# Perceiver block with a top-2 expert layer: four 32-row expert blocks a tile, gating moved into the drain of the attention, a second scatter, and bias rows by SyncE

## Chip, core and metric

One core of one Trainium2 chip. The metric is the device time of one execution in microseconds (us), lower is better. "The time before" is the median of 3 runs; the profile shows one further execution.

## The reference, cut to what matters

```
x = x + cross_attention(layernorm(x), ctx)     # x: 16 x 64 x 256, 16 heads of 16
x = x + bitlinear_attention(layernorm(x))      # weights ternary, activations int8-like
x = x + ffn(layernorm(x)):
    xn    = layernorm(x) * gamma + beta
    probs = softmax(xn @ gate_w)               # 8 experts
    w, idx = top_k(probs, 2); w = w / sum(w)
    for each expert e:  out_e = gelu(xn @ w1[e] + b1[e]) @ w2[e] + b2[e]   # 256 -> 1024 -> 256
    out = sum over the two chosen experts of w * out_e, + x
```

All is float32 outside the integers of the second attention. There are 1024 tokens, so 2048 pairs of a token and an expert.

## The kernel before, in words

**Engines and order.** Each engine has its program written out by hand in `program`, and semaphores order them. The 1024 rows of x are 8 row tiles of 128 in `x_sb`. The attention runs 16 items (8 "cross", 8 "own") through `step(i)` of every engine, software pipelined; i goes from 0 to 17, `LAST` is 16, and the steps 16 and 17 only drain. An own item u leaves its quantised output in `own_out_ints` (DVE, L1146 to L1167), which needs an inverse root from GpSimd (`inverse_root`, L380). PE transposes it (`own_out_transposes`), ACT copies it (`own_out`), PE multiplies (L768), and DVE adds it to the residual (`own_residual`, L1171) and takes the moments of the third layer norm. GpSimd's `third_root` makes their inverse roots.

**Gating.** After the last item, `expert_norms` (DVE, L1252 and L1259) makes the normed rows of two tiles at a time, PE's `logits` transposes them (L599) and multiplies with `gate_sb` (L880), and ACT copies the transposes and the rows. Then DVE works alone on small arrays: softmax, first and second best (L1282 to L1288), `oh_bf` (L1291); PE ranks each choice within its expert (L894 to L899); DVE turns ranks into slots (L1298 to L1325), makes one-hot tables (`tile_eq` L1329, sixteen `place_oh` L1334) and the expert of each block (L1339 to L1350). PE inverts the table of slots (L908), and DVE writes `source_i` and `target_i`. `link` makes each small operation wait for the one ahead of it. SP stores the normed rows with their weights to DRAM (`rows`, L357) and the residual base to the output (L359).

**Expert loop.** Slots are grouped in blocks of `BLOCK` = 64, each block of one expert, `LANES` = 2 blocks a tile of 128 rows, `TILES` = 20 tiles. For tile j, GpSimd gathers the rows (`gather`, L543), the rows of b1 and b2 (`hidden_bias` L550, `out_bias` L556) and scatters the result with an add into the output (L584, each waiting for the landing of the one before). PE's `two_tiles` runs, in order, `hidden(j)` (8 transposes), `rows_transposed(j+2)`, `up(j+1)`, `down(j)`. In `up` (L936, L939) and `down` (L959, L962) block 0 reads the expert's weights in place and block 1 reads a copy; the two blocks use columns 0 to 63 and 64 to 127 of the array. The copies are made by `lane_weights`: two 128x1024 copies a tile on DVE into `w1_lane` (L1373) and two on ACT into `w2_lane`. Each engine reads the number of the expert with `value_load` (L929, L953, L1370, L1622). DVE's loop for tile j is `hidden(j+1)` (bias add, L1365), `lane_weights(j+2)`, `rows_transposed(j+2)` (L1379), `weighted(j)` (L1396, L1399), `keep_weight(j+2)` (L1386, L1389). ACT's is `lane_weights(j)`, `gelus(j)` (L1617). `w1_lane` and `w2_lane` are single buffers: a half of one is written when `up` or `down` of the tile before has used that half.

Of the kernel before, what the change touches and what calls it, by code (L numbers as in the profile page):

```python
# [8 lines left out]
ACT = mybir.ActivationFunctionType  # L9
# [6 lines left out]
P = 128  # L16
# [11 lines left out]
BLOCK = 64  # L28
# [24 lines left out]
STEPS = ADD_AT[-1] + 1  # L53

# [78 lines left out]
def program(nc, x, ctx_in, xWq, xbq, xWk, xbk, xWv, xbv, xWo, xbo, awq, awk, awv, awo,  # L133
# [4 lines left out]
    with ExitStack() as stack:  # L138
# [9 lines left out]

        w1_sb = sb("w1_sb", [P, E, KC, FF])
# [8 lines left out]
        wtern = sb("wtern", [P, 4, KC, D], BF16)  # L158
# [4 lines left out]
        bo_row = sb("bo_row", [P, D])  # L163
        g_row = sb("g_row", [P, 4, D])
        gamma_row = sb("gamma_row", [P, D])
        beta_row = sb("beta_row", [P, D])
# [8 lines left out]
        neg_half = sb("neg_half", [P, 2, T])  # L175
        warm = sb("warm", [P, 1])
# [12 lines left out]
        xn = sb("xn", [P, D])  # L189
        own_xn = xr[:, 6, 0:D]  # L190
        bv_wide = own_xn.rearrange("p (k m) -> p k m", k=KC)
        xcT = sb("xcT", [P, 4 * P])
        qT = sb("qT", [P, KC, P])
        kT = xr[:, 5, 0:D].rearrange("p (k m) -> p k m", k=KC)
        kb = sb("kb", [P, KC, 2, P])
        v_bd = sb("v_bd", [P, 2, 2, PAIRS, VW])
# [7 lines left out]
        o_sb = sb("o_sb", [P, D])  # L204
        own_o = sb("own_o", [P, D])
        oT = sb("oT", [P, KC, P])
        bias_rows = oT[0:3 * KC, 0, :]
        z = sb("z", [P, 3, D])
        zi = sb("zi", [P, 3, D], BF16)
        ziT = sb("ziT", [P, 3, KC, P], BF16)  # L210
# [4 lines left out]
        osq = sb("osq", [P, D])  # L215
        base_f = sb("base_f", [P, 2, T])
        centred = (osq[:], z[:, 2])
        small = sb("small", [P, 2, 8])
        oi = sb("oi", [P, D], BF16)
        oiT = sb("oiT", [P, KC, P], BF16)  # L220
# [14 lines left out]
        w1_lane = xr[:].rearrange("p t r -> p (t r)")[:, 0:KC * FF].rearrange("p (k f) -> p k f", k=KC)  # L235
        w2_lane = x_sb[:].rearrange("p t d -> p (t d)").rearrange("p (c d) -> p c d", d=D)
        gp = reuse(T, E)
        gp2 = reuse(T, E)
# [5 lines left out]
        slots = reuse(T, E)  # L244
        slot_f = reuse(2, T)
        slot_i = sb("slot_i", [P, 2, T], I32)
        cnt = reuse(4, E)
        cnt_i = sb("cnt_i", [P, 2, E], I32)
# [3 lines left out]
        def in_kb(n, first):  # L252
# [4 lines left out]
        block_cmp = in_kb(LANES * TILES, 0).rearrange("p (b j) e -> p b j e", j=TILES)  # L257
        block_f = reuse(LANES, TILES)
        slot_no = sb("slot_no", [P, TILES])
        slot_cmp = in_kb(TILES, LANES * TILES)  # L260
        slot_e = reuse(TILES)
        slot_e_i = sb("slot_e_i", [P, TILES], I32)
# [7 lines left out]
        place_no, token_1, beyond = sb("place_no", [P, P], F16), sb("token_1", [P, T], F16), sb("beyond", [P, 1])  # L270
# [4 lines left out]
        source_i, target_i = sb("source_i", [P, TILES], I32), sb("target_i", [P, TILES], I32)  # L275
# [24 lines left out]
        c_chain, g_pair, slot_tile_ready, tile_eq_ready = (  # L300
            sem(n) for n in ("c_chain", "g_pair", "slot_tile_ready", "tile_eq_ready"))
        g_chain, base_f_ready = sem("g_chain"), sem("base_f_ready")
# [6 lines left out]
        base_stored, rows_stored, slot_e_ready = (sem(n) for n in ("base_stored", "rows_stored", "slot_e_ready"))  # L309
# [8 lines left out]
        x_read, row_copied = sem("x_read"), sem("row_copied")  # L318
        picked_ready = sem("picked_ready")

        block = stack.enter_context(nc.Block())
        CONSTS, TABLES, HEADS_MADE = 17, 9 + LANES, 8
# [3 lines left out]
        def _(sp):  # L326
# [28 lines left out]
            sp.wait_ge(row_copied, T)  # L355
            sp.wait_ge(cw_ready, 1)
            sp.dma_start(rows.rearrange("(t p) r -> p t r", p=P), xr[:]).then_inc(rows_stored, 16)  # L357
            sp.wait_ge(base_ready, T)
            sp.dma_start(out_rows.rearrange("(t p) d -> p t d", p=P), x_sb[:]).then_inc(base_stored, 16)  # L359

            sp.wait_ge(base_stored, 16)
            sp.wait_ge(y_added[0], 16 * (TILES // 2))
            sp.wait_ge(y_added[1], 16 * (TILES // 2))


        @block.gpsimd
# [1294 lines left out]
```

## Time and profile before

| what | us |
|---|---|
| median of 3 runs (384.98 to 387.65) | 387.07 |
| the profiled execution, its own time | 383.67 |
| its span, first to last instruction | 381.9 |
| PE, DVE, ACT, GpSimd busy | 311.5, 226.9, 167.4, 173.6 |

The profiled execution took 383.67 us, its span is 381.9 us: 1.8 us lie outside the span. A start in the profile is counted from the start of the span. An engine name with a q (DVEq) is that engine's sequencer.

### The profile page before, as it was taken

What the parts mean: (1) busy time and instruction counts of PE and PEld (TensorE: products, weight loads), DVE (VectorE), ACT (ScalarE), POOL (GpSimd) and SP (SyncE); (2) the same over time, 40 slices, a digit from 0 to 9 for tenths busy, and PEclk for the clock granted to TensorE, in tenths of its full rate; (3) what the DMA queues carried; (4) which work ended last, traced back from release to release, by engine and by line L of the source; (5) the groups of instructions that cost most, each with busy time, mean ns of one, the idle gap of its engine ahead of it and who ended that gap; (6) DMA issues with size and microseconds to landing.
All of it is one profiled execution on the core that took longest, in us unless ns stands there. A gap on an engine that the chain in (4) does not pass through costs nothing.

```text
span 381.9 us, 8720 instructions
## 1 busy us (share of the span) xinstructions
PE 311.5 (82%) x2859; PEld 196.5 (51%) x2860; DVE 226.9 (59%) x548; ACT 167.4 (44%) x322; POOL 173.6 (45%) x225
## 2 busy tenths in 40 slices
PE   2888879989787876539157999999999999999980
PEld 2766557757575544318122555555555555555550
DVE  2478937787698987654774444555545555544410
ACT  2345775866757765213421333333433334443330
POOL 4026436282748633220044266665565655456411
PEclk9999999999999989555568999999999999999996
DMA  8917057195390300000164235444434445444310
GB/s 246 206 46 232 6 202 253 42 312 215 95 344 6 112 3 1 2 0 0 47 198 161 71 97 109 110 119 123 104 98 98 108 108 135 120 100 97 85 23 0
DMA packets 26104, 42.32 MB, mean 111 GB/s; under 512 B 2902, under 2 KB 20188, under 8 KB 26076
## 3 DMA queue, kind: packets, MB, share of 16 engines
q0 software_dynamic: 7680, 17.92, 19.4%
q10 hardware_dynamic: 10544, 16.78, 13.0%
q1 hardware_dynamic: 7852, 7.26, 7.0%
q8 instruction: 17, 0.28, 0.3%
q14 instruction: 11, 0.09, 0.1%
HBM read 37.71 MB, written 4.75 MB: 111 GB/s over the span
## 4 chain that ended last, share of the span: by engine, by line
PE 62%; DVE 21%; issue 5%; ACT 5%; DMA 2%; POOL 2%; POOLq 0%; ACTq 0%; DVEq 0%; SPq 0%
PE score_banks L936 19%; PE bank_o L959 18%; PE bank_p L599 7%; PE bank_tr L599 4%; PE bank_o L733 3%; PE score_banks L691 2%; PE bank_k L880 2%; DVE rmax L1018 2%; DVE probs L1025 2%; ACT ziT L1436 2%; DMA ctx_sb<-in_ctx 1%; DVE kb L1011 1%; PE bank_v L641 1%; DVE amax L1123 1%; DVE zi L1137 1%
## 5 line engine op out<-in xcount | busy, mean ns | idle before, releaser
L1436 ACT ACTIVATE x_sb<-w_sb 128x1024 f32 x40 | 42.3, 1059 | 111.8 <-PE bank_o L962 100.9
L936 PE MATMUL score_banks<-w_sb,wproj 128*64 x160 | 74.6, 610 | 1.3 <-DVE wproj L1379 0.8
L939 PE MATMUL score_banks<-xr,wproj 128*64 128x512 f32 x160 | 74.6, 610 | 0.0
L959 PE MATMUL bank_o<-w_sb,pT 128*64 x320 | 72.4, 379 | 0.9 <-issue 0.9
L962 PE MATMUL bank_o<-x_sb,pT 128*64 128x256 f32 x320 | 72.4, 379 | 0.0
L1365 DVE TENSOR_TENSOR probs<-score_banks,b_rows 128x512 f32<-128x512 f32 x40 | 27.7, 692 | 55.7 <-PE score_banks L939 55.7
L584 POOL DMA_INDIRECT out<-wproj,target_i x20 | 32.2, 1609 | 61.8 <-DVE wproj L1389 45.9
L959 PEld LDWEIGHTS bank_o<-w_sb,pT 128*64 128x64 f32 x320 | 43.8, 137 | 32.0 <-issue 11.9
L962 PEld LDWEIGHTS bank_o<-x_sb,pT 128*64 128x64 f32 x320 | 43.8, 137 | 0.0
L599 PE MATMUL bank_p<-ident,probs 128*128 128x128 f32 x288 | 43.7, 287 | 0.0
L936 PEld LDWEIGHTS score_banks<-w_sb,wproj 128*64 128x64 f32 x160 | 20.6, 139 | 40.2 <-issue 40.2
L599 PEld LDWEIGHTS bank_p<-ident,probs 128*128 128x128 f32 x288 | 31.5, 144 | 11.6 <-issue 11.1
L1373 DVE COPY xr<-w_sb 128x1024 f32 x40 | 27.9, 700 | 7.0 <-issue 5.2
L1436 ACT ACTIVATE pT<-bank_p 128x512 f32<-128x512 f32 x32 | 19.1, 596 | 17.5 <-PE bank_p L599 17.1
L543 POOL DMA_INDIRECT wproj<-rows,source_i x20 | 20.0, 1000 | 14.4 <-issue 5.5
L1018 DVE TENSOR_REDUCE rmax<-score_banks 128x16 f32<-128x1024 f32 x16 | 19.5, 1220 | 11.5 <-PE score_banks L691 11.5
L556 POOL DMA_INDIRECT ctx_sb<-in_L_ffn_b,slot_e_i x20 | 23.1, 1154 | 6.1 <-issue 6.1
L1617 ACT ACTIVATE pT<-bank_p 128x512 f32<-128x512 f32 x40 | 21.5, 585 | 6.4 <-PE bank_p L599 6.4
L493 POOL TENSOR_SCALAR z<-z,arecip 128x256 f32<-128x256 f32 x24 | 11.9, 510 | 27.2 <-DVE arecip L1130 27.2
L550 POOL DMA_INDIRECT b_rows<-in_L_ffn_b,slot_e_i x20 | 19.0, 952 | 6.1 <-issue 6.1
L691 PE MATMUL score_banks<-kb,qT 32*64 32x128 f32 x512 | 21.3, 280 | 0.5 <-ACT kb L1487 0.4
L733 PE MATMUL bank_o<-v_bd,pT 128*64 128x34 f32 x512 | 19.0, 230 | 2.8 <-ACT pT L1436 2.6
(226 smaller groups left out, 559.6 us busy)
## 6 DMA issues: line engine op xcount, KB each, us to landing
w_sb<-in_L_ffn_w ACTq DMA_DIRECT2D x15, 1024.0 KB, 7.5
rows<-xr SPq DMA_DIRECT2D x1, 1056.0 KB, 5.5
ctx_sb<-in_ctx SPq DMA_DIRECT2D x16, 64.0 KB, 3.5
w_sb<-in_L_ffn_w SPq DMA_DIRECT2D x1, 1024.0 KB, 7.5
out<-x_sb SPq DMA_DIRECT2D x1, 1024.0 KB, 7.7
x_sb<-in_x SPq DMA_DIRECT2D x1, 640.0 KB, 6.4
wproj<-rows,source_i POOLq DMA_INDIRECT x20, 2.9
b_rows<-in_L_ffn_b,slot_e_i POOLq DMA_INDIRECT x20, 4.4
```

The lines of the kernel that those rows point to most:

```text
L584: pool.indirect_dma_start(out_rows, bass.IndirectOffsetOnAxis(ap=target_i[:, j:j + 1], axis=0), y_sb[:, par, :], None, bounds_check=TOK - ...
L599: return pe.transpose(dst, src, idt)
L691: last = pe.matmul(bank_s[j][S * b:S * b + S, P * (2 * r + g):P * (2 * r + g) + P], qT[rows_, g, S * b:S * b + S], kb[rows_, g, :, S * b:S ...
L733: last = pe.matmul(bank_o[S * b:S * b + S, c * VW:(c + 1) * VW], pT[:, place, S * b:S * b + S], v_bd[:, i % 2, b, c, :], start=True, stop= ...
L936: pe.matmul(bank_s[half][0:BLOCK, :], xgT[:, k, 0:BLOCK], w1_sb[:, at(e, 1), k, cols].rearrange("p e f -> p (e f)"), start=(k == 0), stop= ...
L939: last = pe.matmul(bank_s[half][BLOCK:P, :], xgT[:, k, BLOCK:P], w1_lane[:, k, cols], start=(k == 0), stop=(k == KC - 1))
L959: pe.matmul(bank_o[0:BLOCK, 0:D], gT[:, c, 0:BLOCK], w2_sb[:, at(e, 1), c, :].rearrange("p e d -> p (e d)"), start=(c == 0), stop=(c == FC ...
L962: last = pe.matmul(bank_o[BLOCK:P, 0:D], gT[:, c, BLOCK:P], w2_lane[:, c, :], start=(c == 0), stop=(c == FC - 1))
L1018: dve.tensor_reduce(rmax[:], s, AX.X, ALU.max).then_inc(st.max_done, 1)
L1365: dve.tensor_tensor(h_sb[:, g * 512:(g + 1) * 512], bank_s[g][:], b1_rows[:, par, g * 512:(g + 1) * 512], ALU.add).then_inc(h_ready, 1)
L1373: dve.tensor_copy(w1_lane[:, :, cols], w1_sb[:, at(e, 1), :, cols].rearrange("p e k f -> p (e k) f")).then_inc(w1_copied, 1)
L1436: return act.activation(dst, src, ACT.Copy)
```

## The change

Blocks have 32 rows, four to a tile; `TILES` becomes 18. Where both choices of a token fall into one tile, the second is added by a second scatter. b1 and b2 rows come by plain DMAs from SP, one per block. The row tiles 0 to 5 are normed on ACT and GpSimd and gated in steps 13 to 17; only tiles 6 and 7 stay behind. The softmax is reduced to the ratio of the two best. Buffers of the attention are put into one `arena` that the new weight copies reuse.

```diff
-BLOCK = 64
+BLOCK = 32
+EARLY = 6
-        w1_lane = xr[...]                       # one copy
+        w1_lane = [xr[...], arena[...], arena[...]]   # three, w2_lane alike
# SP
+            def biases(j, par):
+                experts = [sp.value_load(tile_e[0:1, b, at(j, 1)], ...) for b in range(LANES)]
+                after(sp, h_ready, 2 * (j - 1))
+                for b, e in enumerate(experts):
+                    sp.dma_start(b1_rows[BLOCK * b:BLOCK * b + BLOCK, par, :],
+                                 b1[at(e, 1), :]....partition_broadcast(BLOCK)).then_inc(b1_ready[par], 16)
+                after(sp, y_sum, j - 1)
+                ...                             # the same four for b2
# GpSimd, attention steps
+            def expert_rows(u):                 # steps 13, 15, 15, 16
+                pool.wait_ge(normed, u + 1)
+                pool.tensor_tensor(xr[:, u, 0:D], xr[:, u, 0:D], gamma_row[:], ALU.mult)
+                pool.tensor_tensor(xr[:, u, 0:D], xr[:, u, 0:D], beta_row[:], ALU.add)
+                if i == LAST - 1:
+                    expert_rows(2)
+                    expert_rows(3)
                 if (u := item(i - 1, "own")) is not None:
                     inverse_root(small[...], ..., own.orms_ready)
# GpSimd, expert loop
+            def scatter(j, k):
+                par = j % 2
+                if k == 1:
+                    pool.wait_ge(y_added[par], 32 * (j // 2) + 16)
+                elif j >= 1:
+                    pool.wait_ge(y_added[1 - par], 32 * ((j - 1) // 2) + 16)
+                pool.indirect_dma_start(out_rows, ...target_i[:, k, j:j + 1]..., compute_op=ALU.add)
             for j in range(TILES):
                 pool.wait_ge(y_ready, j + 1)
+                scatter(j, 0)
                 if j + 4 < TILES:
                     gather(j + 4)
-                hidden_bias(j + 3); out_bias(j + 2)
+                scatter(j, 1)
# PE
+                if i == LAST:
+                    own_out_transposes(adds)    # now behind values(15)
+                    gate_transposes(0)
+                    gate_transposes(1)
                 if adds is not None:
                     own_out(adds)
+                if i == LAST:
+                    for u in range(2):
+                        gate_products(u)
+                        gate_transposes(u + 2)
+                    for u in range(2, 4):
+                        gate_products(u)
...                                             # tiles 4 to 7 behind step 17
-                        last = pe.matmul(bank_s[half][BLOCK:P, :], xgT[:, k, BLOCK:P], w1_lane[:, k, cols], ...)
+                        for b in range(1, LANES):
+                            rows_ = slice(BLOCK * b, BLOCK * b + BLOCK)
+                            last = pe.matmul(bank_s[half][rows_, :], xgT[:, k, rows_], w1_lane[b - 1][:, k, cols], ...)
...                                             # down alike
# DVE
+            for u in range(EARLY, T):
+                own_residual(u); moments(own, u, 2); third_variance(u); centred_row(u)
+            for u in range(EARLY, T):
+                late_row(u)
+            for lo, hi in ((0, EARLY), (EARLY, T)):
+                dve.wait_ge(logit_done, hi)
+                for k in range(TOPK):
+                    best(k, lo, hi)             # 3 linked operations
+                    chosen(k, lo, hi)           # 3 (k = 0) or 2 (k = 1)
+                both(lo, hi)
-            for n in range(N):
-                last = dve.tensor_scalar(place_oh[:, n, :], place_no[:], flat_slot[:, n:n + 1], None, ALU.is_equal)
+            for n in range(0, N, 4):
+                dve.tensor_tensor(place_oh[:, n:n + 4, :], ..., ALU.is_equal)
             def two_tiles(r, more=True):
                 for par in range(2):
                     j = 2 * r + par
+                    if more:
+                        experts = lane_experts(j + 2)        # three value_loads
+                        lane_weights(j + 2, 0, experts)      # three copies
                     if more or par == 0:
                         hidden(j + 1, 1 - par, r + par)
                     if more:
-                        lane_weights(j + 2, 0)
-                        lane_weights(j + 2, 1)
                         rows_transposed(j + 2)
+                        lane_weights(j + 2, 1, experts)      # three copies
                     weighted(j, par, r)
                     if more:
                         keep_weight(j + 2, par, r + 1)
# ACT
+                experts = lane_experts(j)
+                lane_weights(j, 0, experts)
+                gelus(j)
+                lane_weights(j, 1, experts)
```

Besides: DVE's moments of own items 4 and 5 move behind `own_out_ints` of their step; ACT gets `normed_rows`, `gate_columns` and `residual_base` calls in the steps 14 to 16; the base and the rows are stored in three and two parts; the weights of the two choices are worked out on GpSimd (`shares`); `source_i` and `target_i` need four more small operations.

## Rows read from the trace of the kernel before

**Rows 1.** Stretch: PE, PEld, DVE, ACT, POOL busy (instructions), PE clock, DMA share, GB/s

```profile
220.00:260.00 40.00, 40.00 (x288) 21.63 (x286) 21.16 (x44) 14.53 (x19) 22.89 (x20) 1.00 0.48 115
```

**Rows 2.** The chain of waits in order of time, 140 to 215 us: start, length, what

```profile
170.99 1.87 PE bank_k L880 x8
...
182.00 0.24 DVE wproj L1274
...
186.38 0.24 DVE oh_bf L1291
...
196.87 3.05 DMA wproj<-rows,source_i
```

**Rows 3.** Timeline of PE in the drain: start, length, line, instruction

```profile
157.61 1.93 PE L733 MATMUL bank_o<-v_bd,pT 128*64 128x34 f32 x32
...
164.30 0.40 PE L599 MATMUL bank_p<-ident_bf,oi 128*128 128x128 bf16 x2 [4.22 <-DVE oi L1167]
```

**Rows 4.** Timeline of GpSimd, end of the attention

```profile
132.15 1.23 POOL L479 TENSOR_SCALAR xr<-x_sb,mv,rboth 128x256 f32<-128x256 f32 x1
133.47 1.81 POOL L486 TENSOR_TENSOR z<-xr,g_row 128x768 f32<-128x768 f32 x1
```

**Rows 5.** Timeline of DVE, tables of slots

```profile
190.99 0.49 DVE L1329 TENSOR_TENSOR z<-tile_no,slot_tile 128x320 f16<-128x320 f16 x1
191.40 3.19 DVE L1334 TENSOR_SCALAR probs<-place_no,wproj 128x128 f16<-128x128 f16 x16
```

**Rows 6.** Timeline of DVE, one tile of the expert loop

```profile
263.63 0.69 DVE L1365 TENSOR_TENSOR probs<-score_banks,b_rows 128x512 f32<-128x512 f32 x1 [1.02 <-PE score_banks L939]
264.58 1.48 DVE L1373 COPY xr<-w_sb 128x1024 f32 x2 [0.26 <-issue]
265.98 0.42 DVE L1379 COPY wproj<-bank_tr 128x256 f32<-128x256 f32 x1
267.09 0.42 DVE L1396 TENSOR_TENSOR wproj<-bank_o,ctx_sb 128x256 f32<-128x256 f32 x1 [0.69 <-PE bank_o L962]
...
268.12 0.23 DVE L1386 SCALAR_TENSOR_TENSOR wproj<-tile_no,wproj 128x8 f32<-128x8 f16 x1 [0.22 <-DVE wproj L1399]
268.38 0.16 DVE L1389 TENSOR_REDUCE wproj<-wproj 128x1 f32<-128x8 f32 x1
...
271.92 0.69 DVE L1365 TENSOR_TENSOR probs<-score_banks,b_rows 128x512 f32<-128x512 f32 x1 [1.03 <-PE score_banks L939]
```

**Rows 7.** Line L1370: DVE's reads of an expert number, ns min/median/max

```profile
L1370 DVEq TENSOR_LOAD <-tile_e x40: 297/305/553, 197.0 to 355.7; - x40
```

**Rows 8.** Timeline of DVE, first and last output of the loop

```profile
217.47 0.42 DVE L1396 TENSOR_TENSOR wproj<-bank_o,ctx_sb 128x256 f32<-128x256 f32 x1 [0.96 <-PE bank_o L962]
...
371.88 0.42 DVE L1396 TENSOR_TENSOR wproj<-bank_o,ctx_sb 128x256 f32<-128x256 f32 x1 [4.74 <-PE bank_o L962]
```

**Rows 9.** Groups by line: busy us, mean ns of one, idle before and its releaser

```profile
L962 PE MATMUL bank_o<-x_sb,pT 128*64 128x256 f32 x320 | 72.4, 379 | 0.0
...
L1373 DVE COPY xr<-w_sb 128x1024 f32 x40 | 27.9, 700 | 7.0 <-issue 5.2
...
L733 PE MATMUL bank_o<-v_bd,pT 128*64 128x34 f32 x512 | 19.0, 230 | 2.8 <-ACT pT L1436 2.6
```

**Rows 10.** Timeline of ACT, one tile of the expert loop

```profile
267.18 1.06 ACT L1436 ACTIVATE x_sb<-w_sb 128x1024 f32 x1 [0.66 <-PE bank_o L962]
268.14 1.07 ACT L1617 ACTIVATE pT<-bank_p 128x512 f32<-128x512 f32 x2
```

**Rows 11.** Line L584: GpSimd's scatters, ns min/median/max, and the time to landing

```profile
L584 POOL DMA_INDIRECT out<-wproj,target_i x20: 1567/1612/1640, 219.2 to 373.5; - x20
...
DMA to landing us min/median/max: 2.7/3.8/3.9
```

**Rows 12.** Timeline of GpSimd, the last scatter

```profile
373.52 1.57 POOL L584 DMA_INDIRECT out<-wproj,target_i  x1 [3.95 <-DVE wproj L1399]
```

**Rows 13.** SP's own timeline: DMA issues

```profile
4.02 1.11 SPq L332 DMA_DIRECT2D ctx_sb<-in_ctx  x2
```

More of the change, by code:

```diff
@@ L825, in step @@
                     own_queries_keys(i + 1)
-                if adds is not None:
+                if adds is not None and i < LAST:
                     own_out_transposes(adds)
@@ L893, in _ @@
[L893 to L900 removed]
+            bank_p0_read()
@@ new lines, in _ @@
+            pe.matmul(ranks[:, 0:m], before[:], flat[:, 0:m], start=True, stop=False, skip_group_check=True)
+            for s in range(1, EARLY):
+                pe.matmul(ranks[:, s * E:m], ones_bf[:], flat[:, 0:m - s * E], start=False, stop=False, skip_group_check=True)
+            for t in range(EARLY):
+                pe.matmul(ranks[:, m:n + E], ones_bf[:], oh_bf[:, t, :].unsqueeze(1).to_broadcast([P, T - EARLY + 1, E]),
+                          start=False, stop=False, skip_group_check=True)
@@ L901, in _ @@
+            pe.wait_ge(oh_ready, 2)
+            pe.matmul(ranks[:, m:n], before[:], flat[:, m:n], start=False, stop=True, skip_group_check=True)
+            for t in range(EARLY, T):
+                last = pe.matmul(ranks[:, (t + 1) * E:n + E], ones_bf[:], oh_bf[:, t, :].unsqueeze(1).to_broadcast([P, T - t, E]),
+                                 start=False, stop=True, skip_group_check=True)
             last.then_inc(rank_done, 1)
-            pe.wait_ge(tile_tokens_ready, TOPK)
+            pe.wait_ge(tile_tokens_ready, 1)
@@ L1205, in step @@
                     own_square(u)
-                if late is not None:
-                    own_residual(late)
-                    moments(own, late, 2)
                 if (u := item(i + 2, "own")) is not None:
@@ L1216, in step @@
                     own_out_ints(QUANT_AT.index(i))
+                if late is not None and i <= LAST - 1:
+                    own_residual(late)
+                    moments(own, late, 2)
                 if i == 0:
@@ new lines, in both @@
+            def both(lo, hi):
+                s = slice(lo, hi)
+                dve.tensor_tensor(oh_bf[:, s], oh[:, 0, s], oh[:, 1, s], ALU.add).then_inc(oh_ready, 1)
+                dve.tensor_tensor(gm[:, 3, s], gm[:, 1, s], gm[:, 0, s], ALU.subtract).then_inc(max_ready, 1)
+            for u in range(EARLY, T):
+                own_residual(u)
+                moments(own, u, 2)
+                third_variance(u)
+                centred_row(u)
+            for u in range(EARLY, T):
+                late_row(u)
@@ L1553, in step @@
                     copy_probs(i - 1, 1)
+                if i == LAST - 1:
+                    own_out(ADD_AT.index(i))
+                    for v in range(2, 5):
+                        normed_rows(v)
                 if t is not None:
@@ L1562, in step @@
                     own_key_blocks(u, i + 1)
-                if i in ADD_AT:
+                if i in ADD_AT and i != LAST - 1:
                     own_out(ADD_AT.index(i))
```

537 lines of the change are left out of this document (295 added, 242 removed).

## The prediction

> **What bounds the kernel now.** I read the busy time by stage first. In the expert loop PE is busy 40.00 of 40 us at clock 1.00, the reader sees DVE at 21.16 and ACT at 14.53 [rows 1]. The spacing of one DVE line over two tiles gives the period, 271.92 - 263.63 = 8.29 us [rows 6]; from the output of tile 0 (217.47) to that of tile 19 (371.88) are 154.4 us [rows 8]. Then the chain of waits, for what no loop hides: the gating is alone on the path from 164 to 182 us (8 gate products of two row tiles cost 1.87 us, four times, between waits), DVE's selection runs from 182.00 to 186.38 + 0.24, and the first gather starts at 196.87 [rows 2]. I call that moment S. So three stretches matter: up to S, the entry and the loop, and the tail behind the last output.
>
> **Drain and gating, up to S.** PE ends `values(15)` at 157.61 + 1.93 = 159.5 and then waits until 164.30 for DVE's `own_out_ints(7)` [rows 3]. After the change `values(15)` goes ahead of `own_out_transposes(6)`, and about 1.5 us earlier, to 158.0. Into the gap come four tiles of gating. A product of one tile costs 1.87/2 = 0.94 us [rows 2]; a pair of transposes some 0.40, by the pair at 164.30 [rows 3]. So 4 x 1.34 = 5.4 us, and 0.9 us for the sixth item's transposes and `own_out` make 158.0 + 6.3 = 164.3: the transposes for item 7 start where they start now, though DVE is then ready about 2 us earlier. The gap of 4.22 us is filled, not shortened. GpSimd's rows cost 1.81/3 = 0.60 us per 128x256 operation, at the other end 1.23 by the contended one [rows 4]; two tiles of them, 2.4 to 4.9 us, stand ahead of the inverse root that `own_out_ints(6)` needs. I let them cost nothing since PE's order binds there; uncovered they cost 2.5 us.
>
> Behind 164.3 come the own product, residual, moments, the root on GpSimd and two `late_row`, 4.7 us as now to the start of the gating, so DVE is free at 169.0. Selection: now 186.62 - 182.00 = 4.6 us with 17 linked steps of about 0.26. After the change, 11 such steps for tiles 0 to 5 (2.8 us), then 11 for the last two at 0.21 (2.3 us), with 0.4 us for the sums: 174.5 instead of 186.6, 12.1 us earlier. PE's own last gating (four tiles, 5.4 us behind 166) ends by 171.8, under the first selection; I add 0.2. From the one-hot to S are now 196.87 - 186.62 = 10.25 us. The ranks lose 0.4 (only two of eight tiles are left), the small chain has 9 steps instead of about 15 and loses 1.5, the sixteen place tables (3.19 us) become four operations of 512 elements at 0.6 each by the 0.49 us of a 320-element one, 2.4 [rows 5], which gives 0.7. The block comparison (504 elements against 280), its reduction and one more step for `source_i` add 0.6. Net 2.0. S moves from 196.87 to about 182.9: minus 13.9 us. Bounds: -10 if the late rows and PE's gating add, -16 if PE's gap shortens too.
>
> **The expert loop on PE.** 32-row blocks make four pairs of load and product where there were two. `down` has 16 steps a tile, 72.4/320 = 0.226 us each, with both column groups side by side: this line alone fills 3.6 us a tile, and 8.29 have no room for that twice beside `up` [rows 6, 9]. Four pairs must be issued in a step now. The trace has cheap products on column groups of 64: 512 of L733 in 19.0 us, 0.037 us a pair [rows 9]. Four are 0.15, under 0.226; a step of `up` streams twice the columns. So I take 8.29 a tile for PE as it is.
>
> The Trainium skill, page "TensorE: Matmul & The Clock Gate", section "Wait — 56ns, not 53.3ns?", has a rule against this: with hardware decode off, each MATMUL costs the sequencer about 62 ns. By it a step of `down` would take 0.248, a tile 0.4 us more, and PE alone would ask 8.6 us. The 0.037 us a pair of L733 disagrees, so the sum goes without it.
>
> **The expert loop on DVE.** Here the change puts its weight. Count one tile of the new order. A copy of 128x1024 lasts 0.70 [rows 9] and an unheld successor starts 0.08 before its end (L1379 at 265.98, the pair ends 266.06 [rows 6]): 0.62 each. Six copies 3.7 (two now); two bias adds at 0.61, 1.2; `rows_transposed` 0.34; `weighted` to `keep_weight` 268.12 - 267.09 = 1.03; from there to the reduce 0.26 [rows 6]. That is 6.57 us. Then come three reads of expert numbers, which the sequencer does in order before it can send the next copy. Now one such read lies between the second bias add (263.63) and the copy (264.58): 0.95 us from start to start [rows 6]. A further one costs at least its 0.305 us [rows 7] and at most 0.95; I take 0.6, for the second copy of the pair starts 0.78 behind the first where it could at 0.62, held by its read. So 0.95 + 1.2 = 2.15, and DVE needs 8.7 us a tile. With 0.1 for GpSimd's contention: 8.8 against PE's 8.29. DVE becomes the bound, and its 4 us of waiting a tile is gone. Lower end 8.3 (PE's period, if the reads hide behind waits), upper 9.4 (0.95 a read).
>
> Length: DVE's copies pace outputs 0 to 15, 15 x 8.8 = 132.0. The last two tiles have no copies, and DVE, which lagged behind PE, catches up: about 5.7, then 5.6 (PE's `hidden`, Gelu and `down`). 143.3 instead of 154.4: minus 11.1. Of it two tiles less are -16.6, DVE's 15 x 0.51 takes 7.6 back, and the catching up gives 2.1.
>
> ACT has six copies of 1.06 and 1.07 for two Gelus, 7.4 us [rows 10], with three reads of 0.6 it is 9.2 if nothing overlaps; successive copies overlap by 0.08 as on DVE, the reads in part run under the last copy, and so 8.2 to 8.7: covered by DVE's 8.8, and 15 x 0.4 = 6 us more if nothing overlaps, inside the upper end. GpSimd loses both bias gathers and gets a second scatter of 1.61 us [rows 11]. That one waits for the landing of the first (3.8 us), and behind it in the queue stand the next tile's first scatter and gather. From first to second scatter 3.8 + 0.8, then 1.6, in all 6.2 us: under 8.8. SP issues 8 DMAs a tile, 1.11/2 = 0.56 each [rows 13], 4.4 us plus four reads of 0.6: 6.8, and the bias is asked for two tiles ahead. Both cost nothing in the loop; if SP's issue were 0.9 it would pace at 9.2, inside my upper end.
>
> **Entry.** From S to the output of tile 0 are now 217.47 - 196.87 = 20.6 us [rows 2, 8]. The first gather (3.05) covers the first copies only in part: DVE has three reads (1.2 more), three copies and three more small steps ahead of `rows_transposed(0)`, so `up(0)` starts 1.3 later; then tile 1 has its reads (2.15) and three copies before `hidden(0)`, of which `up(0)` covers most. Stepping DVE's order through gives 23.0: plus 2.4. Bounds 0 and 5.
>
> **Tail.** From the last `weighted` to the last scatter 373.52 - 371.88 = 1.64 stays [rows 8, 12]. The second scatter adds one landing, 2.7 (the least of the landings, nothing else runs) [rows 11], and 0.8 to get going: plus 3.5. Bounds 2.7 and 5.4.
>
> **Sum.** -13.9 + 2.4 - 11.1 + 3.5 = -19.1. The profiled execution's 383.67 (span 381.9 and 1.8 around it) becomes 364.6; the median of the runs, 3.4 above it, becomes 387.07 - 19.1 = 368.0.
>
> **Rivals.** (A) The forecast, DVE at 8.8: 368, own range 363 to 373. Chance 0.45.
> (B) The reads hide and PE stays the bound: for it speaks that copies hide reads now; against, that reads stand behind `keep_weight`, 0.16 us long. 15 x 0.5 = 7.5 less: 360.5. Chance 0.17.
> (C) A tile of DVE costs 9.4, or ACT, SP or a late gather adds as much: 15 x 0.6 = 9 more, 377. For it, GpSimd's 1.23 for 256 elements against 0.60 [rows 4] shows how far one operation can stretch. Chance 0.2.
> (D) The drain gives little: GpSimd's rows hold up the roots (2.5 to 5 us) and PE's order the rest; S comes 8 earlier, not 13.9: 374. Chance 0.12.
> (E) The other side: four column groups of 32 don't run side by side. The place is `down`'s 16 steps and `up`'s 8; each pair of groups would take its own turn, 0.226 more in `down` and twice that in `up`, 7.2 us a tile, 18 x 7.2 = 130 less the 19: about 498. It decides from 19/18 = 1.1 us above DVE's 8.8, that is a `down` step of over 0.29 us with `up` unchanged. Against it: two groups already share a step, and L733's rate. Chance 0.06, with everything milder above 383.
>
> The range: A to D from 359 to 379, 8 in 10. A measurement of this kernel can tell about 1% from no change. Below 383.2: 0.93; within 1%: 0.03; above 390.9: 0.04.
>
> **What would show it.** S near 183, and PE almost without idle time between 158 and 165. In the loop the period of the bias add near 8.8, DVE busy without waits on PE, about 2 us of "issue" idle ahead of the first copy of a tile, PE waiting about 0.5 us on L1365 before its transposes. The four lines of a step start within some 0.1 us and the steps stay 0.21 to 0.23 apart. Two scatters at the end, 3.5 apart. Wrong if PE shows no wait and the period is 8.3 (B), if PE's steps lengthen (E), if PE waits on the gather or SP's biases (C), or if `own_out_transposes(7)` starts after 166 (D).

## The result, and the profile after

The changed kernel took 368.68 us (median of 4 runs, 368.39 to 369.95) beside 386.02 us for the kernel before on the same chip, a ratio of 0.957 (0.950 to 0.964). A ratio compares the means of the fast executions, those not more than 1.5% above the fastest of their kernel; medians and ranges are over all. The forecast was 368.0 us. In a later session, with 6 runs, it took 369.25 us beside 383.91: 0.962 (0.958 to 0.966). The execution profiled first took 368.39 us, its span is 366.6 us.

The terms, from one profiled execution of each kernel:

| term | forecast | before | after | measured |
|---|---|---|---|---|
| S, start of the first gather | -13.9 | 196.87 | 182.97 | -13.9 |
| S to the output of tile 0 | +2.4 | 20.60 | 22.49 | +1.9 |
| first to last output | -11.1 | 154.41 | 149.74 | -4.7 |
| last output to last scatter | +3.5 | 1.64 | 5.11 | +3.5 |
| last scatter to the end of the span | 0 | 8.38 | 6.29 | -2.1 |
| sum | -19.1 | 381.9 | 366.6 | -15.3 |

So the time came out within 0.7 us of the forecast, in part by luck. Like with like, the profiled 383.67 us should have become 364.6 and became 368.39: the loop gave 6.4 us less than its term, and the end of the span and the entry gave 2.6 of it back. The 3.8 us that are left were hidden by the step from the profiled execution to the median: the forecast carried over the 3.4 us that lay between them before (387.07 - 383.67), and after the change they are 0.3 apart. With its fourth run the median of the kernel before is 386.02, so that the gain is 17.3 us where 19.1 were forecast.

The busy time by stage, the same columns and stretch as [rows 1]:

```profile
220.00:260.00 40.00, 37.58 (x478) 18.86 (x474) 28.93 (x59) 31.18 (x38) 18.48 (x13) 1.00 0.44 106
```

PE is no longer busy throughout (40.00 before), DVE has 28.93 us where it had 21.16, and ACT twice its work.

Timeline of DVE, one tile and a little more of the loop, answering to [rows 6]:

```profile
268.66 0.41 DVE L1506 TENSOR_TENSOR wproj<-bank_o,ctx_sb 128x256 f32<-128x256 f32 x1
...
269.93 0.16 DVE L1499 TENSOR_REDUCE wproj<-wproj 128x1 f32<-128x8 f32 x1
272.82 1.39 DVE L1482 COPY arena<-w_sb 128x1024 f32 x2 [2.73 <-issue]
...
275.94 0.41 DVE L1489 COPY wproj<-bank_tr 128x256 f32<-128x256 f32 x1
276.27 1.28 DVE L1482 COPY arena<-w_sb 128x1024 f32 x2
277.47 0.68 DVE L1482 COPY xr<-w_sb 128x1024 f32 x1
278.08 0.41 DVE L1506 TENSOR_TENSOR wproj<-bank_o,ctx_sb 128x256 f32<-128x256 f32 x1
278.52 0.35 DVE L1509 TENSOR_SCALAR wproj<-wproj 128x256 f32<-128x256 f32 x1
279.09 0.23 DVE L1496 SCALAR_TENSOR_TENSOR wproj<-tile_no,wproj 128x8 f32<-128x8 f16 x1 [0.22 <-DVE wproj L1509]
279.35 0.16 DVE L1499 TENSOR_REDUCE wproj<-wproj 128x1 f32<-128x8 f32 x1
281.71 1.32 DVE L1482 COPY arena<-w_sb 128x1024 f32 x2 [2.20 <-PE score_banks L1065]
```

From the reduce (L1499) to the next copy (L1482) DVE stands still: 2.73 us, then 2.20. The first is put down to "issue", the second to PE. Two waits of about one length, one of them put down to an engine, need a second look: PE is itself waiting for DVE then. What is shared by both is the row of the sequencer, the three reads of expert numbers a tile (L1475; [rows 7] has the one of before):

```profile
L1475 DVEq FUSED_REGOPS  x89: 57/190/216, 184.1 to 336.1; - x89
L1475 DVEq TENSOR_LOAD <-tile_e x54: 299/302/545, 183.5 to 335.7; - x54
```

Timeline of DVE, the first output of the loop, the last one at the full period, and the last two [rows 8]:

```profile
205.46 0.41 DVE L1506 TENSOR_TENSOR wproj<-bank_o,ctx_sb 128x256 f32<-128x256 f32 x1
...
341.72 0.41 DVE L1506 TENSOR_TENSOR wproj<-bank_o,ctx_sb 128x256 f32<-128x256 f32 x1
...
347.83 0.43 DVE L1506 TENSOR_TENSOR wproj<-bank_o,ctx_sb 128x256 f32<-128x256 f32 x1 [2.86 <-PE bank_o L1090]
...
355.20 0.43 DVE L1506 TENSOR_TENSOR wproj<-bank_o,ctx_sb 128x256 f32<-128x256 f32 x1 [6.55 <-PE bank_o L1090]
```

The first two lie 15 intervals apart, 136.26 us, so the period is 9.08 us. The last two intervals are 6.11 and 7.37.

Timeline of PE, three steps of `down` (four 32-row products each), for [rows 9]:

```profile
262.71 0.38 PE L1085 MATMUL bank_o<-w_sb,pT 128*32 x1
262.73 0.38 PE L1090 MATMUL bank_o<-x_sb,pT 128*32 128x256 f32 x1
262.73 0.39 PE L1090 MATMUL bank_o<-arena,pT 128*32 128x256 f32 x2
262.93 0.38 PE L1085 MATMUL bank_o<-w_sb,pT 128*32 x1
...
263.14 0.38 PE L1085 MATMUL bank_o<-w_sb,pT 128*32 x1
```

All four start within 0.02 us, and the steps are 0.22 and 0.21 apart: rival E, one turn for each pair of groups, is out. The Trainium skill, page "TensorE: Matmul & The Clock Gate", section "Wait — 56ns, not 53.3ns?", has about 62 ns a MATMUL in the sequencer with hardware decode off; as an estimate, four would be 0.248 us. This trace has 0.215 for four, 54 ns each, so that bound does not hold here; whether hardware decode was off, no row shows.

The chain of waits between the attention and the gating (for [rows 2, 3]):

```profile
149.35 0.68 POOL xr L551
150.10 0.73 POOL xr L553
150.83 0.87 POOL xr L551
151.78 0.79 POOL xr L553
152.57 0.54 POOL small L434
...
155.07 0.41 DVE x_sb L1299
155.47 0.14 issue
155.61 1.10 PE bank_p L704 x4
156.73 0.61 ACT pT L1550
157.34 0.24 issue
157.58 1.93 PE bank_o L855 x32
```

GpSimd's four row operations (3.2 us) stand ahead of the root L434 that DVE's `own_out_ints(6)` needs, DVE's `own_residual(5)` (L1299) is queued behind that, and PE's transposes of item 15 need the bank that L1299 reads. `values(15)` starts at 157.58, not 1.5 us earlier than before (157.61). In the kernel before, `own_residual` stands ahead of `own_out_ints`; the change put it behind, and not only the moments that follow it.

Timeline of ACT, the last tile ([rows 10] has a tile of before):

```profile
346.10 2.00 ACT L1550 ACTIVATE arena<-w_sb 128x1024 f32 x2 [1.49 <-PE bank_o L1090]
348.01 1.04 ACT L1550 ACTIVATE x_sb<-w_sb 128x1024 f32 x1
348.96 1.07 ACT L1747 ACTIVATE pT<-bank_p 128x512 f32<-128x512 f32 x2
349.91 2.00 ACT L1550 ACTIVATE arena<-w_sb 128x1024 f32 x2
351.81 1.05 ACT L1550 ACTIVATE x_sb<-w_sb 128x1024 f32 x1
```

Timeline of GpSimd, the scatters of the last two tiles ([rows 12] has the last one of before):

```profile
349.79 1.55 POOL L688 DMA_INDIRECT out<-wproj,target_i  x1 [0.30 <-issue]
354.27 1.55 POOL L688 DMA_INDIRECT out<-wproj,target_i  x1 [2.92 <-DMA out<-wproj,target_i]
356.79 1.55 POOL L688 DMA_INDIRECT out<-wproj,target_i  x1 [0.97 <-DVE wproj L1509]
360.31 1.55 POOL L688 DMA_INDIRECT out<-wproj,target_i  x1 [1.96 <-DMA out<-wproj,target_i]
```

ACT works without a pause from 346.10 to 352.86: three copies, two Gelus, three copies. The last two scatters are 3.52 apart. The issue itself is as long as before [rows 11].

### The profile page after: what moved, and what is told of

Read it like the earlier page. It is cut to its first block, busy times and chain, and to the rows that moved or that the text cites. A ratio compares the mean times of both kernels' runs of the same rounds, so it can differ in the third digit from the quotient of the medians.

```text
span 366.6 us, 11228 instructions
## 1 busy us (share of the span) xinstructions
PE 292.4 (80%) x3606; PEld 179.5 (49%) x3607; DVE 251.8 (69%) x578; ACT 228.3 (62%) x385; POOL 174.8 (48%) x237
## 4 chain that ended last, share of the span: by engine, by line
DVE 38%; PE 24%; issue 14%; DVEq 10%; ACT 6%; POOL 3%; DMA 2%; ACTq 1%; POOLq 1%; SPq 0%
DVEq L1475 7%; DVE arena L1482 6%; DVE probs L1471 5%; DVE xr L1482 4%; PE score_banks L1060 4%; PE bank_o L855 3%; ACT arena L1550 3%; PE bank_p L704 3%; PE score_banks L796 2%; PE bank_tr L704 2%; PE bank_o L1085 2%; DVE rmax L1146 2%; DVE probs L1153 2%; DVE wproj L1509 1%; DVE wproj L1506 1%
## 5 line engine op out<-in xcount | busy, mean ns | idle before, releaser
L1550 ACT ACTIVATE arena<-w_sb 128x1024 f32 x72 | 72.1, 1053 | 50.0 <-PE bank_o L1090 41.2
L1482 DVE COPY arena<-w_sb 128x1024 f32 x72 | 47.6, 701 | 43.3 <-PE score_banks L1065 24.3
L1060 PE MATMUL score_banks<-w_sb,wproj 128*32 x144 | 66.7, 606 | 8.2 <-issue 6.4
L1085 PE MATMUL bank_o<-w_sb,pT 128*32 x288 | 65.3, 379 | 2.5 <-ACT x_sb L1550 1.4
L1065 PE MATMUL score_banks<-arena,wproj 128*32 128x512 f32 x288 | 66.8, 606 | 0.0
L1065 PE MATMUL score_banks<-xr,wproj 128*32 128x512 f32 x144 | 66.7, 607 | 0.0
L1090 PE MATMUL bank_o<-arena,pT 128*32 128x256 f32 x576 | 65.4, 379 | 0.0
L1090 PE MATMUL bank_o<-x_sb,pT 128*32 128x256 f32 x288 | 65.3, 379 | 0.0
L1085 PEld LDWEIGHTS bank_o<-w_sb,pT 128*32 128x32 f32 x288 | 31.5, 110 | 33.8 <-issue 13.2
L704 PEld LDWEIGHTS bank_p<-ident,probs 128*128 128x128 f32 x272 | 29.0, 141 | 22.5 <-issue 10.6
L1060 PEld LDWEIGHTS score_banks<-w_sb,wproj 128*32 128x32 f32 x144 | 14.5, 111 | 45.5 <-issue 45.5
L1090 PEld LDWEIGHTS bank_o<-arena,pT 128*32 128x32 f32 x576 | 33.4, 110 | 0.0
L1550 ACT ACTIVATE pT<-bank_p 128x512 f32<-128x512 f32 x32 | 19.1, 596 | 21.0 <-PE bank_p L704 20.5
L1482 DVE COPY xr<-w_sb 128x1024 f32 x36 | 24.6, 683 | 0.0
```

The source lines that it names most:

```text
L704: return pe.transpose(dst, src, idt)
L1060: pe.matmul(bank_s[half][0:BLOCK, :], xgT[:, k, 0:BLOCK], w1_sb[:, at(e, 1), k, cols].rearrange("p e f -> p (e f)"), start=(k == 0), stop= ...
L1065: last = pe.matmul(bank_s[half][rows_, :], xgT[:, k, rows_], w1_lane[b - 1][:, k, cols], start=(k == 0), stop=(k == KC - 1))
L1085: pe.matmul(bank_o[0:BLOCK, 0:D], gT[:, c, 0:BLOCK], w2_sb[:, at(e, 1), c, :].rearrange("p e d -> p (e d)"), start=(c == 0), stop=(c == FC ...
L1090: last = pe.matmul(bank_o[rows_, 0:D], gT[:, c, rows_], w2_lane[b - 1][:, c, :], start=(c == 0), stop=(c == FC - 1))
L1482: last = dve.tensor_copy(w1_lane[b - 1][:, :, cols], w1_sb[:, at(experts[b - 1], 1), :, cols].rearrange("p e k f -> p (e k) f"))
```

## The experiments

Two numbers are read of each: the median with its ratio to the kernel before on the same chip (95% interval), and the terms in the profiled execution. The runs e1 to e4 are compared with 383.11 us for the kernel before, f1 to f4 with 384.56, g1 to g4 with 383.91.

| run | median us (lowest to highest) | ratio | S | period | last output | last scatter |
|---|---|---|---|---|---|---|
| the change | 368.68 (368.39-369.95) | 0.957 (0.950-0.964) | 182.97 | 9.08 | 355.20 | 360.31 |
| e1_reads_early | 359.18 (358.29-359.63) | 0.939 (0.936-0.942) | 184.66 | 8.23 | 345.12 | 350.21 |
| e2_extra_read | 381.55 (379.97-386.3) | 0.997 (0.994-0.999) | 185.48 | 9.73 | 368.55 | 373.65 |
| e3_block64 | 375.8 (374.94-376.58) | 0.981 (0.978-0.985) | 184.72 | 8.62 | 362.62 | 368.01 |
| e4_one_scatter | 365.61 (363.39-368.41) | 0.953 (0.949-0.958) | 188.41 | 9.10 | 360.24 | 361.83 |
| f1_residual_first | 364.69 (362.49-367.08) | 0.947 (0.942-0.952) | 181.77 | 9.08 | 353.90 | 359.00 |
| f2_base_later | 368.59 (368.16-374.19) | 0.958 (0.952-0.963) | 188.75 | 9.06 | 360.68 | 365.77 |
| f3_pool_bias | 373.76 (373.3-375.59) | 0.973 (0.968-0.979) | 184.75 | 9.29 | 359.55 | 364.84 |
| f4_all | 355.74 (352.04-357.21) | 0.925 (0.920-0.929) | 178.43 | 8.23 | 338.88 | 343.99 |
| g1_change_again | 369.25 (368.56-370.62) | 0.962 (0.958-0.966) | 185.04 | 9.06 | 356.25 | 361.35 |
| g2_reads_residual | 354.03 (351.42-355.26) | 0.920 (0.916-0.925) | 179.74 | 8.24 | 340.44 | 345.53 |
| g3_last_tile_shared | 368.6 (367.51-369.87) | 0.959 (0.955-0.963) | 184.51 | 9.08 | 353.90 | 360.83 |
| g4_all_four | 351.67 (350.56-352.87) | 0.915 (0.911-0.919) | 177.86 | 8.31 | 337.33 | 343.85 |

**e1_reads_early** moves DVE's three reads for tile j+2 ahead of the weighting of tile j-1, where the sequencer does them while the engine is still copying.

```diff
-                        experts = lane_experts(j + 2)
-                        lane_weights(j + 2, 0, experts)
-                        hidden(j + 1, 1 - par, r + par)
-                        rows_transposed(j + 2)
-                        lane_weights(j + 2, 1, experts)
-                    weighted(j, par, r)
-                        keep_weight(j + 2, par, r + 1)
+                    experts = lane_experts(j + 2)
+                    weighted(j - 1, 1 - par, r - 1 + par)
+                    keep_weight(j + 1, 1 - par, r + par)
+                    lane_weights(j + 2, 0, experts)
+                    hidden(j + 1, 1 - par, r + par)
+                    rows_transposed(j + 2)
+                    lane_weights(j + 2, 1, experts)
...                                             # the first and the last tiles follow suit
```

> Theory (DVE's reads of expert numbers stand alone ahead of the first copy of a tile and make DVE the bound): with the three reads of tile j+2 issued ahead of weighted(j-1), under the copies that DVE still works on, the idle time of 2.2 to 2.9 us ahead of the first copy falls below 1 us, the period of weighted falls from 9.08 to 8.3 to 8.4 us (PE or ACT), and the time from 368.7 to about 357.5. Rival (the nine pieces of DVE work, ACT's six copies or PE's four column groups set the pace): the idle time moves elsewhere, the period stays within 0.1 of 9.08 and the time within 2 of 368.7.

The same stretch of DVE's timeline:

```profile
273.40 0.16 DVE L1499 TENSOR_REDUCE wproj<-wproj 128x1 f32<-128x8 f32 x1
274.95 1.39 DVE L1482 COPY arena<-w_sb 128x1024 f32 x2 [1.39 <-PE score_banks L1065]
```

The gap falls to 1.39 us here (1.2 to 1.4 in the tiles around it), not below 1 us as expected, and is now a true wait on PE: PE is busy again for 40.00 us in the window from 220 to 260 us. The period is 8.23 us, 0.86 less, and the kernel 9.5 us faster; 11.2 were expected. DVE does the same work in the same order round the loop, so the reads were what made it the bound. Over 15 intervals that is 12.9 us; 1.7 of it go again in the last interval but one (7.82), and S of this profile is 1.7 later, of which more under g1.

**e2_extra_read** puts one more, unused read ahead of those three.

```diff
+                dve.value_load(tile_e[0:1, 0, at(j, 1)], min_val=0, max_val=E - 1)
```

> One more read of an expert number on DVE for each tile, its result unused. Theory: a read in this place costs its whole sequencer time, 0.6 to 0.85 us; period 9.7 to 9.95, 15 such periods and two in the entry: 10 to 14 us more, 379 to 383. Rival (something else sets the pace and the reads hide beside it): at most 3 us more.

The period grows by 0.64 us, the median by 12.9. Span against span it is 13.3: 9.6 from first to last output, 1.2 in the entry, and 2.5 from a later S, which is no part of the price. The 0.64 us are the price of one read in this place, about twice the 0.302 us of its TENSOR_LOAD: the arithmetic on registers behind it (0.19) counts as well, and what the last 0.15 are is not shown.

**e3_block64** keeps all but the block size: 64 rows, two to a tile, 20 tiles.

```diff
-BLOCK = 32
+BLOCK = 64
```

> The changed kernel with blocks of 64 rows, two to a tile, 20 tiles; gating in the drain, second scatter and bias rows by SP stay. Theory: S (start of the first gather) stays at 183 or up to 0.8 earlier (smaller block comparison), DVE has two reads fewer to do and waits again, PE paces at 8.29, first to last output 154 us: about 372 to 374, so the four blocks a tile bring some 4 of the 17 us and the drain the rest. Rival (the four blocks bring most of it, the drain little): over 380.

At 375.8 us it is slower than the 372 to 374 expected. S is 184.72, near the 185.04 of the change's repeat (g1), the entry takes 18.26 us instead of 22.49, and first to last output 159.6 instead of 149.7. Span against span, the drain and the rest of the change are worth 381.9 - 374.8 = 7.1 us, and the smaller blocks another 8.2. The theory gave the blocks 4 and the drain the rest, so neither it nor its rival has the shares right. Its period of 8.62 is not the 8.28 of before, though PE has the same products; DVE's single read does not set it: at 273.0 it starts and by 273.5 it is over, while the copy behind it waits for PE until 275.58. It is PE that stands still, 0.17 to 0.73 us put down to "issue" ahead of `up` (L1060) in every second tile; what holds it there stays open.

**e4_one_scatter** leaves out the second scatter, and with it the second choice of tokens whose two choices lie in one tile.

```diff
                 scatter(j, 0)
                 if j + 4 < TILES:
                     gather(j + 4)
-                scatter(j, 1)
...                                             # the waits count one landing a tile
```

> The second scatter is left out, and with it the second addition for tokens whose two choices fall into one tile. Theory: in the loop it is hidden, only the wait for the landing at the end goes: 3.5 us less, 365. Rival (the second scatter holds up gathers or shares DMA engines, and the tile is paced by it): the period falls by 0.3 or more and the time by 8 or more. Other side (the end is set by something else): no change.

The period stays (9.10), so the second scatter is hidden in the loop as forecast. From last output to last scatter are 1.59 us for 5.11, and from there to the end 4.8 for 6.3, 5.0 us in all. The median falls by 3.1, 3.6 against the repeat, near the 3.5 expected; the intervals of the ratios overlap (0.949 to 0.958 and 0.950 to 0.964), so the terms settle this and not the time.

**f1_residual_first** takes up the chain of 149 to 157 us.

```diff
+                if late is not None and i == LAST - 1:
+                    own_residual(late)
                 if i in QUANT_AT:
                     own_out_ints(QUANT_AT.index(i))
                 if late is not None and i <= LAST - 1:
-                    own_residual(late)
+                    if i < LAST - 1:
+                        own_residual(late)
```

> The change's kernel, 368.7 us, with one edit ahead of the tile loop: in the step in which TensorE waited 3.81 us at 155.61 for VectorE's copy of the last residual but one (own_residual(5)), that residual comes ahead of own_out_ints(6) again, as in the kernel before. Theory: that wait is what took away the forecast gain of 1.5 us ahead of values(15); values(15) starts near 155 to 156 rather than 157.58, the first gather 1 to 2.5 us earlier, and the time is 366 to 367.7. Rival: GpSimd's root of the last row behind its expert rows, and VectorE's own order, end the same stretch a moment later; then the first gather moves by less than 0.5 us and the time stays within 0.5 of the change's.

PE's timeline of this run, and then the same two groups in the repeat of the change:

```profile
153.69 1.27 PE L704 MATMUL bank_p<-ident,probs 128*128 128x128 f32 x8 [1.46 <-ACT probs L1565]
155.84 1.13 PE L855 MATMUL bank_o<-arena,pT 128*64 128x34 f32 x32 [0.88 <-ACT pT L1553]
```

```profile
157.16 1.08 PE L704 MATMUL bank_p<-ident,probs 128*128 128x128 f32 x4 [3.80 <-DVE x_sb L1299]
159.13 1.93 PE L855 MATMUL bank_o<-arena,pT 128*64 128x34 f32 x32 [0.89 <-ACT pT L1550]
```

The stretch of the products in this run, and then in the repeat, the same columns as [rows 1]:

```profile
156.00:157.00 1.00, 0.97 (x32) 0.85 (x30) 0.96 (x4) 0.00 (x0) 0.92 (x2) 1.00 0.00 0
```

```profile
160.00:161.00 1.00, 1.00 (x21) 0.93 (x20) 0.00 (x0) 0.00 (x0) 0.00 (x0) 0.50 0.00 0
```

The wait of 3.8 us is gone and the 32 products take 1.13 us instead of 1.93. Those are the two levels of TensorE's clock, 2.4 and 1.2 GHz: the granted clock is 1.00 here and 0.50 in the repeat, where PE had stood idle for 3.80 us just ahead of the slower transposes and products. The gain, 4.0 us to the change and 4.6 to its repeat, is over the 1 to 2.5 expected. The interval of the ratios touches that of the change (0.942 to 0.952 and 0.950 to 0.964), lies apart from that of the repeat (0.958 to 0.966), and the gain is confirmed on top of e1 (g2).

**f2_base_later** moves three `residual_base` of ACT behind the copy of the last `oiT`.

```diff
-                    for v in range(3):
-                        residual_base(v)
...
+            residual_base(0)
+            residual_base(1)
             gate_columns(5)
...
+            residual_base(2)
```

> The change's kernel with ScalarE's three residual_base of the first tokens moved from ahead of to behind the copy that the last output projection waits for. Theory: the copy of the last oiT starts at about 164.2 instead of 165.21, the last residual and the first gather come 1 us earlier, the time is about 367.7. Rival: the place of these three in the gating that follows costs as much as it gives; the first gather doesn't move.

368.59 against 368.68 and 369.25: the rival holds, and f4 against g2 says the same. Four of its seven executions took 368.16 to 368.59 us, three 373.85 to 374.19, and the profiled one is of the three: its S of 188.75 says nothing of the edit.

**f3_pool_bias** lets GpSimd gather the bias rows again.

```diff
# GpSimd, behind the gather(j + 4)
+                if j + 3 < TILES:
+                    hidden_bias(j + 3)
+                if j + 2 < TILES:
+                    out_bias(j + 2)
# SP
-            biases(0, 0)
-            biases(1, 1)
-            ...
```

> The change's kernel with the bias rows fetched by two indirect gathers on GpSimd's queue again, as before, instead of SyncE's eight plain broadcasts a tile. Theory (VectorE sets the loop): GpSimd then issues five transfers a tile, about 6 to 7 us of its time in a period of 9.08; the period stays within 0.1 us and the time within 1.5 of the change's 368.7. Rival: the two scatters and three gathers in one queue pace the loop; the period grows by 0.3 us a tile or more, 5 us or more in all, and the broadcasts are then a necessary part of the change.

Between the theory and its rival: 5.1 us slower (4.5 against the repeat), period 9.29, 0.21 more. GpSimd's queue does not pace it, for its first scatter still waits for DVE. What is longer are DVE's own copies. In DVE's timeline and GpSimd's:

```profile
269.38 1.28 DVE L1505 COPY arena<-w_sb 128x1024 f32 x2
270.58 0.95 DVE L1505 COPY xr<-w_sb 128x1024 f32 x1
```

```profile
268.47 0.95 POOL L684 DMA_INDIRECT ctx_sb<-in_L_ffn_b,slot_e_i  x1 [0.30 <-issue]
269.73 1.89 POOL L706 DMA_INDIRECT out<-wproj,target_i  x1 [0.30 <-issue]
```

The copy from 270.58 lies beside a scatter that GpSimd is issuing and takes 0.95 us, where its like in the change, at 277.47, took 0.68; the scatter takes 1.89 where others take 1.57. Over the window from 225 to 345 us this copy takes 773 ns in the mean here and 677 ns in the change; there are two of them a tile, which makes 0.19 of the 0.21 us. The Trainium skill, page "SBUF — State Buffer", section "🔬 SBUF: two separate sides", says that VectorE in a two-port mode and GpSimd exclude one another on a shared pair of ports; these rows agree with it in that both are longer side by side, and show neither the copy's mode nor which of the two held the ports. The 15 intervals explain 3.1 us of 4.9 in the spans, the other 1.8 is a later S. So SP's broadcasts earn their place in the change, by taking work from beside DVE rather than from GpSimd's queue.

**f4_all** has the diffs of e1, f1 and f2 together, **g2_reads_residual** only those of e1 and f1.

> The run with the reads ahead of the weighting (359.2 us) with both edits of the other two runs as well. If each is worth what its theory says (1 to 2.5 and 1 us ahead of the first gather), 356 to 357.5; if their rivals hold, 359.

> The reads ahead of the weighting and the residual ahead of the integers, without the third edit. With the reads alone the time was 359.2 us, with all three edits 355.7. If the residual carries the 3.5 us: 355.7 to 356.5. If moving ScalarE's residual_base carries part of it, in spite of its 0 alone: 357 to 358.5.

354.03 us for g2, under the 355.7 to 356.5 expected, beside 359.18 for e1 in an earlier session: the residual is worth 5.1 us there, 1.9% in the ratios, whose intervals lie apart. f4 (0.925), 355.74 us and under the 356 to 357.5 expected, and g2 (0.920) can't be told apart.

**g1_change_again** is the change's kernel, unchanged.

> The change's kernel once more, beside the other three. Its time was 368.7 us; two kernels that differ from it only ahead of the tile loop gave 364.7 and 368.6 us, and the first gather of five kernels with one and the same code up to it lay between 182.97 and 188.41 us. If this scatter belongs to the executions and not to the edits, the first gather lies anywhere in that range and the median within 366 to 370 us; if moving the residual is worth what the run with it showed, this kernel is 1 to 4 us slower than that one.

369.25 us, 4.6 above f1. Eight profiled executions have the change's code ahead of the loop. Their S lies at 182.97 (the first profile), 184.51, 184.66, 184.72, 184.75, 185.04, 185.48 and 188.41; the four with the residual moved have 177.86 to 181.77. So the S of 182.97, which met the forecast to 0.1 us, is the lowest of eight.

**g3_last_tile_shared** gives DVE, idle there, two of each three `w2` copies of the last tile.

```diff
# DVE, behind hidden(17)
+            shared_weights(0, experts)
             weighted(n - 1, 0, TILES // 2 - 1)
+            shared_weights(1, experts)
# ACT, last tile
-                lane_weights(j, 0, experts)
+            lane_weights(TILES - 1, 0, experts, 2)   # one copy for three
...                                             # the second half alike; PE waits for both engines
```

> The change's kernel, but of the last tile's w2 copies VectorE, idle there (waits of 2.86 and 6.55 us), makes those of blocks 3 and 2, and ScalarE only those of block 1. Theory: the last interval of 7.37 us is ScalarE's chain of three copies, two Gelus and three copies (2.90 + 0.95 + 2.90 us) with a last half of products behind it; with one copy for three on ScalarE it falls by 2 to 3.5 us, and so does the time (365.2 to 366.7), if the scatters follow. Rival: the last outputs come earlier but the four scatters of the last two tiles, each waiting for the landing of the one ahead (3.7 us), set the end; then the time falls by less than 1 us.

Timeline of GpSimd:

```profile
350.86 1.64 POOL L689 DMA_INDIRECT out<-wproj,target_i  x1 [0.30 <-issue]
355.48 1.55 POOL L689 DMA_INDIRECT out<-wproj,target_i  x1 [2.97 <-DVE wproj L1512]
357.33 1.55 POOL L689 DMA_INDIRECT out<-wproj,target_i  x1 [0.31 <-issue]
360.83 1.55 POOL L689 DMA_INDIRECT out<-wproj,target_i  x1 [1.94 <-DMA out<-wproj,target_i]
```

The last interval falls from 7.37 to 5.14 us, so its cause is ACT's chain. But the time falls by 0.65 us only, which the intervals of the ratios don't tell from nothing: from the output of tile 16 to the last scatter it was 12.48 and is 12.07. The first scatter of the last tile (357.33) now follows the one ahead of it with 0.31 of idle time. That one, at 355.48, is the second scatter of tile 16 and needs nothing of tile 17, so DVE, which the row names, can't have released it; it stands 4.62 us behind the first of its tile, as the pair of the change (354.27 - 349.79 = 4.48) that the profile puts down to the landing. The scatters in a row set the end: the rival holds.

**g4_all_four** has the diffs of f4 and g3.

> All edits together: reads ahead, residual first, residual_base later, last tile's copies shared. The three without the last gave 355.7 us; less 2 to 3.5 for the last interval, 352.2 to 353.7; by the rival (scatters in a row set the end) 355.

351.67 us, 0.5 under the theory's lower end of 352.2. It is the fastest kernel of the study, 8.5% under the kernel before and 17.6 us under the repeat of the change in the same session. Against g2 (354.03) the intervals of the ratios still overlap (0.911 to 0.919 and 0.916 to 0.925), so the last 2.4 us are likely and not settled. The profiles give the shared copies 0.8 of them: from the output of tile 16 to the last scatter it is 12.46 us in g2 and 11.66 here. Another 1.9 is an earlier S (177.86 for 179.74), which no edit of g3 touches.

## Why the prediction was right in its time and wrong in some of its steps

**S.** The part behind the attention went as worked out: selection until 174.5 forecast and 174.6 measured (L1401), then 8.4 us to S, forecast 8.4. The step ahead of it failed: "about 1.5 us earlier, to 158.0" for `values(15)`, and with it "I let them cost nothing since PE's order binds there" of GpSimd's rows. The rows did bind, through the root, `own_out_ints(6)` and the residual queued behind it on DVE. In the first profile `values(15)` kept its place, and so ended 1.5 us later than forecast. What made up for it is the next term, "158.0 + 6.3 = 164.3": from the end of `values(15)` to the transposes of item 7 are 4.36 us (159.51 to 163.87), not 6.3. In the repeat, at a granted clock of 0.50, they are 5.31 (161.06 to 166.37). So about 1 us of the difference is a term priced too high, and about 1 us is the clock of the first profile, 0.67 from 160 to 170 us against 0.50 or 0.51 in the other profiles of the change. The S of the repeat is 2.07 later; 1.56 of it already stood ahead of all this, at the residual before (147.67 for 146.11), and the rest came behind (last residual 168.35 for 166.27). Two errors cancelled in the first profile, and f1 and g2 show what the residual's place in that chain costs: 4 to 5 us, idle time and clock together.

**The loop on PE.** 8.29 us a tile was right: it is the period once DVE is out of the way (8.23 in e1). Rival E is out.

**The loop on DVE.** DVE became the bound, the mechanism of the forecast (A), and its period was mis-sized: 8.8 forecast, 9.08 measured, 4.3 us over 15 intervals. Without the reads the count held, 6.57 forecast, 9.08 - 2.62 = 6.46 measured. The term that failed is "0.95 + 1.2 = 2.15" for the three reads. From the start of the reduce to that of the copy are 2.89 us across the turn of the loop and 2.36 within it, on average 2.62. In the unrolled pass ahead of the loop it is 2.00 (199.75 to 201.75 in g1), within 0.15 of the forecast: what was left out is the arithmetic on the loop's register (5 and 6 FUSED_REGOPS among the reads of a tile in the loop, 3 in that pass) and the turn of the loop itself, half of 0.53 us a tile. The step from 0.6 for "a further one" is right (0.64 in e2). Rival B was out by position, not by principle: the reads hide when they are moved (e1). C did not come about, as neither the period nor the sum reached its value.

**The last two intervals.** 5.7 and 5.6 forecast, 6.11 and 7.37 measured, 2.2 us in all. The forecast let PE's chain set them. In the last one, 1.8 us of the 2.2, it was ACT's six copies and two Gelus (g3); what adds 0.4 us to the one before was not tried.

**Entry.** 22.5 (21.9 in the repeat) for 23.0. The four blocks cost it 4.2 us against blocks of 64 (e3), where it is 2.3 shorter than before.

**Tail.** +3.5 to the last scatter was right to 0.1 us (3.47). That the rest of the span shrank from 8.38 to 6.29 was in no term. It is 4.8 with one scatter (e4) and 6.8 in e3; why it was 8.38 before stays open.

**D** named the right danger with the wrong size: GpSimd's rows do hold up the root, and the S of 184.5 to 185.5 in most executions is 1.6 to 2.6 us above the forecast, not 5.9.

## What to carry to other kernels

In this kernel, reading an expert number into a register (`value_load`) cost DVE's queue 0.6 us a read where the engine had nothing long left to do (e2), and nothing that the period shows where it was issued ahead of work already released (e1). So put the reads ahead of the last long instructions of the tile before, not behind the small ones. When an engine is the bound, count its order start to start, with what its sequencer does in the loop's turn, and check it with one pass outside the loop.

A forecast that lands on the total can hide two errors of opposite sign: compare it term by term, and with a second profile where a stretch depends on the clock.

## What the runs showed of the hardware

- Four 32-column groups of float32 products run side by side at the step time of two 64-column groups: 0.215 us in `down` here, 0.21 in e3, the weight loads included.
- A 128x1024 copy on DVE took 0.68 us alone and 0.81 to 0.95 beside GpSimd's issue of an indirect DMA (f3); the issue of a scatter stretched from 1.57 to 1.89.
- SP issued plain broadcasts of bias rows at 0.45 us each (1.81 for four), below the 0.56 taken from [rows 13], and paced nothing.
- Eight profiled executions with one code up to S differ there by up to 5.4 us. The granted clock differs at both ends: from 160 to 170 us it is 0.67 in the earliest (182.97), 0.50 or 0.51 in the others, and from 140 to 150 us it is 0.50 in the latest (188.41) and 0.83 to 1.00 in the others.
